# Decay heads: the diagonal block transposed as two 64-row tiles, the value products moved to the middle of every second slot

**Trace summary.** The page is one execution under the profiler, slowest core; times in us unless marked ns, Lnnn a source line. Parts: engine busy times, 40 slices in busy tenths (PEclk is TensorE's granted clock), DMA queues, the critical chain, the costliest instruction groups (busy, mean ns, idle before and its releaser), DMA issues. The chain is left out here.

```text
span 3161.3 us, 47974 instructions
## 1 busy us (share of the span) xinstructions
PE 2785.7 (88%) x15761; PEld 1689.4 (53%) x15761; DVE 1916.0 (61%) x4248; ACT 1543.3 (49%) x2936; POOL 972.3 (31%) x1386
## 2 busy tenths in 40 slices
PE   8999999999997199997896199997869999988879
PEld 3444444444445089986553089987435554534543
DVE  7678888788726844443555844443866663527852
ACT  4257777777761055453212055453435654345644
POOL 4322222222201144453001144453364442111021
PEclk9999999999998599998998599999879999998989
DMA  8722222222214143433003134433354442200001
GB/s 291 236 62 64 78 70 64 76 72 64 74 42 152 41 93 84 98 74 71 23 0 115 45 91 85 100 72 76 108 133 110 106 108 76 53 1 0 0 7 47
DMA packets 185015, 249.79 MB, mean 79 GB/s; under 512 B 40905, under 2 KB 129737, under 8 KB 184801
## 3 DMA queue, kind: packets, MB, share of 16 engines
q1 hardware_dynamic: 153024, 212.12, 22.7%
q0 software_dynamic: 30720, 33.98, 6.8%
q10 hardware_dynamic: 1056, 1.02, 0.1%
HBM read 154.49 MB, written 90.92 MB: 78 GB/s over the span
## 5 line engine op out<-in xcount | busy, mean ns | idle before, releaser
L2058 DVE CUSTOM_DVE_ANT_0 s0Ah_SD<-s0Ah_ps_s,s0Ah_table 128x1024 f32<-128x1024 f32 x512 | 608.0, 1223 | 148.9 <-PE s0Ah_ps_s L2116 147.3
L2082 ACT ACTIVATE s0Ah_PM<-s0Ah_ps_x 128x512 f32<-128x512 f32 x1024 | 529.6, 601 | 186.7 <-PE s0Ah_ps_x L2141 97.3
L2116 PE MATMUL s0Ah_ps_s<-s0Ah_plus_k,s0Ah_plus_q 48*128 48x512 f32 x1024 | 408.5, 459 | 1.0 <-DVE s0Ah_mx L2058 0.5
L2038 POOL TENSOR_TENSOR s0Ah_DG<-s0Ah_SD,s0Ah_mx 128x128 f32<-128x128 f32 x512 | 205.1, 401 | 547.5 <-DVE s0Ah_mx L2058 547.5
L2116 PEld LDWEIGHTS s0Ah_ps_s<-s0Ah_plus_k,s0Ah_plus_q 48*128 48x128 f32 x1024 | 160.8, 185 | 239.5 <-DVE s0Ah_mx L2058 154.9
L2161 PE MATMUL s0Ah_ps_v<-s0Ah_PM,s0A_V 128*17 128x512 f32 x2048 | 271.9, 603 | 0.0
L2141 PE MATMUL s0Ah_ps_x<-s0Ah_plus_q,s0Ah_plus_k 50*128 50x512 f32 (+3 forms) x640 | 236.3, 386 | 0.0
L2339 DVE CUSTOM_DVE_ANT_0 s4Ch_SD<-s4Ch_ps_s,s4Ch_table 128x264 f32<-128x264 f32 x448 | 168.2, 429 | 83.6 <-PE s4Ch_ps_s L2420 81.1
L2141 PE MATMUL s0Ah_ps_x<-s0Ah_minus_q,s0Ah_minus_k 50*128 50x512 f32 (+3 forms) x640 | 218.5, 389 | 0.0
L2368 ACT ACTIVATE s4Ch_PM<-s4Ch_ps_x 128x512 f32<-128x512 f32 (+1 forms) x256 | 131.1, 564 | 113.8 <-PE s4Ch_ps_x L2447 113.7
L2150 PE MATMUL s0Ah_ps_x<-top_ident,s0Ah_DG 128*128 128x128 f32 x512 | 168.6, 329 | 0.0
(11 more groups left out here) (461 smaller groups left out, 6658.5 us busy)
## 6 DMA issues: line engine op xcount, KB each, us to landing
s1W_raw_w<-in_L_ffn_w SPq DMA_DIRECT2D x16, 1024.0 KB
s3W_raw_w<-in_L_ffn_w SPq DMA_DIRECT2D x16, 1024.0 KB
s0A_parts<-s0Ap_sp_top SPq DMA_DIRECT2D x24, 512.0 KB
s0A_parts<-s0Ap_sp_rest SPq DMA_DIRECT2D x24, 512.0 KB
s0Ah_plus_q<-s0A_parts SPq DMA_DIRECT2D x64, 128.0 KB, 2.6
s0Ah_plus_k<-s0A_parts SPq DMA_DIRECT2D x64, 128.0 KB, 3.0
s0Ah_minus_q<-s0A_parts SPq DMA_DIRECT2D x64, 112.0 KB, 2.6
s0Ah_minus_k<-s0A_parts SPq DMA_DIRECT2D x64, 112.0 KB, 2.8
```

The costliest lines, as they stand in the source:

```text
L2038: nc.gpsimd.tensor_tensor(DG[p % 3][:, r * TB + t, :], SD[i % NSD][:, t * P:(t + 1) * P], mx[p % 3][:, r * TB + t:r * TB + t + 1].to_broad ...
L2058: nc.vector.tensor_tensor_reduce(SD[i % NSD][:, :], ps_s[i % 2][:, :, :].rearrange("p a n -> p (a n)"), table[:, (TB - 1 - t) * P:(TB - 1 ...
L2082: nc.scalar.activation(PM[n % NPB][:, :], ps_x[u % NX][:, :], ACT.Exp).then_inc(e_ok, 1)
L2116: x = nc.tensor.matmul(ps_s[i % 2][:, half, :], q[at(r), t * P:(t + 1) * P], k[at(r), half * GT:(half + 1) * GT], start=True, stop=True)
```

**Old kernel.**

| what | value |
| --- | --- |
| median of three runs | 3158.85 us |
| profiled execution, its own time | 3163.12 us |
| its span | 3161.3 us |
| TensorE matmuls busy | 2785.7 us (88%) |
| VectorE busy | 1916.0 us (61%) |
| ScalarE busy | 1543.3 us (49%) |
| VectorE's decay pass (L2058) | 512 x 1223 ns |
| exponentials (L2082) | 1024 x 601 ns |
| diagonal transposes (L2150) | 512 x 329 ns |

**Computes.**

```python
scores = jnp.einsum('bhqd,bhkd->bhqk', qh, k_rec) / math.sqrt(d)
t = jnp.arange(s, dtype=jnp.float32)
decay = jnp.exp(-LAMBDA_DECAY * jnp.abs(t[:, None] - t[None, :]))
scores = scores * decay[None, None, :, :]
attn = jax.nn.softmax(scores, axis=-1)
out = jnp.einsum('bhqk,bhkd->bhqd', attn, v_rec)
```

**Patch.** The slot begins with the half that holds the diagonal block ("turn" 0) and then takes the other ("turn" 1). The transpose of the diagonal block is two transposes of 64 rows and 64 output columns each: one after turn 0, on the row half of the shifted scores, the other at the end of the slot, on the other row half; the second waits for the first by a semaphore. The value products of every odd slot move from its end to the place after the first of these transposes. Both exponentials of a slot wait for the end of the slot's last matmul, where each waited for its own half.

```diff
--- before.py
+++ after.py
@@ -1952,16 +1952,19 @@
     ones_ok, zero_ok = ph.sem("ones_ok"), ph.sem("zero_ok")
     s_mm, m_ok, dg_ok = ph.sem("s_mm"), ph.sem("m_ok"), ph.sem("dg_ok")
     x_mm, e_ok, pv_mm, ov_ok = ph.sem("x_mm"), ph.sem("e_ok"), ph.sem("pv_mm"), ph.sem("ov_ok")
-    nr_ok, table_ok = ph.sem("nr_ok"), ph.sem("table_ok")
+    nr_ok, table_ok, near_mm = ph.sem("nr_ok"), ph.sem("table_ok"), ph.sem("near_mm")
     N = NP * U
     OD, OS = OD
     at = lambda r: slice(r * 64, r * 64 + SROW)
     with_m = lambda r: slice(r * 64, r * 64 + MROW)
 
-    def use_of(i, half):
+    def use_of(i, turn):
 
         turns = min((i + TURN) // U + 1, NP)
-        return 2 * i + half + turns
+        return 2 * i + turn + turns
+
+    def turn_of(t, half):
+        return half ^ (t // G)
 
     def turn_use(p):
         return 2 * max(p * U - TURN, 0) + p if p else 0
@@ -2074,9 +2077,9 @@
                 nc.scalar.activation(NM[:, :], ps_x[u % NX][0:U, 0:P], ACT.Copy, scale=-1.0).then_inc(e_ok, 1)
 
             def exps(i):
-                for half in range(2):
-                    u, n = use_of(i, half), 2 * i + half
-                    act.wait_ge(x_mm, START + u + 1)
+                act.wait_ge(x_mm, START + use_of(i, 1) + 1)
+                for turn in range(2):
+                    u, n = use_of(i, turn), 2 * i + turn
                     if n >= NPB:
                         act.wait_ge(pv_mm, START + (n - NPB) // 4 + 1)
                     nc.scalar.activation(PM[n % NPB][:, :], ps_x[u % NX][:, :], ACT.Exp).then_inc(e_ok, 1)
@@ -2125,10 +2128,10 @@
                     pe.wait_ge(e_ok, START + u + 1 - NX)
                 nc.tensor.transpose(ps_x[u % NX][0:U, 0:P], mx[p % 3][:, :], ident[:, :]).then_inc(x_mm, 1)
 
-            def shifted(i, half):
+            def shifted(i, turn):
                 p, t, r = i // U, i % U // 2, i % 2
-                u = use_of(i, half)
-                if half == 0 and i % U == 0:
+                u, half = use_of(i, turn), turn_of(t, turn)
+                if turn == 0 and i % U == 0:
                     pe.wait_ge(minus_in[p % 2], LOADS * (p // 2 + 1))
                     pe.wait_ge(rows_in[p % 2], ROWS * (p // 2 + 1))
                 if u >= NX:
@@ -2140,22 +2143,26 @@
                     if lo < hi:
                         x = nc.tensor.matmul(bank[:, lo:hi], k[with_m(r), t * P:(t + 1) * P],
                                              q[with_m(r), half * GT + lo:half * GT + hi], start=True, stop=True)
-                if cut == after:
+                if turn == 1:
                     x.then_inc(x_mm, 1)
 
-            def diagonal(i):
+            def diagonal(i, z):
+
                 p, t, r = i // U, i % U // 2, i % 2
-                u = use_of(i, t // G)
+                u = use_of(i, 0)
+                at_z = slice(z, z + P // 2)
+                lo = t % G * P + z
                 pe.wait_ge(dg_ok, START + p * U + 2 * t + 2 - r)
-                nc.tensor.transpose(ps_x[u % NX][:, t % G * P:(t % G + 1) * P], DG[p % 3][:, r * TB + t, :],
-                                    ident[:, :]).then_inc(x_mm, 1)
+                return nc.tensor.transpose(ps_x[u % NX][:, lo:lo + P // 2], DG[p % 3][at_z, r * TB + t, :],
+                                           ident[at_z, at_z])
 
             def values(p, t):
                 for r in range(2):
                     n = 2 * p + r
                     for half in range(2):
-                        j, w = 2 * r + half, 4 * (p * TB + t) + 2 * r + half
-                        pe.wait_ge(e_ok, START + use_of(2 * (p * TB + t) + r, half) + 1)
+                        j, turn = 2 * r + half, turn_of(t, half)
+                        w = 4 * (p * TB + t) + 2 * r + turn
+                        pe.wait_ge(e_ok, START + use_of(2 * (p * TB + t) + r, turn) + 1)
                         if t == 0:
                             pe.wait_ge(ov_ok, START + p)
                         x = nc.tensor.matmul(ps_v[j * 32:j * 32 + HD + 1, :], V[:, n // H, n % H, t, :],
@@ -2176,17 +2183,18 @@
                 ahead = i + AHEAD
                 if (i + TURN) % U == 0 and (i + TURN) // U < NP:
                     turned((i + TURN) // U)
-                diag = i % U // 2 // G
-                for half in range(2):
-                    if ahead < N:
-                        score(ahead, half)
-                    shifted(i, half)
-                    if half == diag and diag == 0:
-                        diagonal(i)
-                if diag == 1:
-                    diagonal(i)
+                near, far = i % 2 * 64, (1 - i % 2) * 64
+                if ahead < N:
+                    score(ahead, 0)
+                shifted(i, 0)
+                diagonal(i, near).then_inc(near_mm, 1)
                 if i % 2 == 1 and i >= 3:
                     values((i - 3) // U, (i - 3) % U // 2)
+                if ahead < N:
+                    score(ahead, 1)
+                shifted(i, 1)
+                pe.wait_ge(near_mm, START + i + 1)
+                diagonal(i, far).then_inc(x_mm, 1)
             values(NP - 1, TB - 1)
 
 
```

**Outcome.** The edit cost 2.9% of the run time.

The kernel became slower: 3252.69 us (median of 9 runs, 3248.36 to 3267.43) against 3160.51 us (10 runs of the kernel before in the same series). The ratio is 1.0291, with a 95% interval of 1.0262 to 1.032: 92 us more, where the forecast was 70 us more. The loss lies in this stage: its exponentials start from 171.4 to 929.2 us in the profiled execution before, and from 171.0 to 1044.6 us in the one after.

The account below looks back on a forecast made before the run. TensorE bounds the decay heads at 2.82 us a pair; after the change a 3.17 us score-buffer loop would. 241 x 0.35 + 15 x 0.13 = 86 us at most, 70 likeliest: 3229 us, range 3165 to 3265.

Parts of the forecast that it names:

- TensorE bounds the stretch before: Decay heads before the change: TensorE sets a pair of slots at 2.82 us; VectorE needs 2 x 1.23, ScalarE's exponentials 2.07.
- the score buffers close the longest loop: Odd slots, two score buffers: second score half, VectorE, release, next first half, half transpose, values sum to 3.17 us, 0.35 above before.
- ScalarE's loop is clearly shorter: Odd slots, three banks: the loop through both exponentials, waiting for the slot's end, takes 2.95 us, second to 3.17 us.
- 86 us worked out: Whole decay stage: 241 pairs lose 0.35 us and the last 15 pairs 0.13 us, 86 us at most.
- the discount of 16 us: Last step of the sum: TensorE's gain may shorten the loop's steps, so 70 us is likeliest, where 86 was the most.
- the pair of 2.82 us: Decay heads before the change: a pair of slots takes 2.82 us on TensorE, 256 times.
- TensorE saves 0.26 us a pair: Diagonal transposes: two 64-row ones run beside work on the other row half, saving half of 0.26 us per slot.
- the way to the other side: Row halves overlap so well that the pair falls to VectorE's 2.6 us, 56 us less, 3103 us; chance of faster 0.13.

**Why the prediction was right, and where its sizes were off.**

**The main cause.** The value products were put between the two halves of a score, and between the exponentials and the shifted half that needs their bank. TensorE issues in order, scores have two buffers and shifted scores three banks. So two loops close through every odd slot (a loop leads from the filling of a buffer, through the engine that empties it, back to the next filling, with all that stands between in TensorE's queue), and each holds the values' 0.98 us. The pair of slots became 0.376 us longer on average, 96 us over 256 pairs, against 92 us measured. With the values put back at the end of the slot, and nothing else changed back, the kernel took 3174.87 us in place of 3252.69 (3160.51 before the change); with both loops shortened (the second score half issued ahead of the values, and exponentials over 128 of 512 columns) and the values and the split transposes left as changed, it took 3128.35 us.

**That TensorE bounds the stretch before: right.** The prediction held TensorE for the engine that sets the pace of this stage. Its records covered 600 of 600 us in the middle of the stage; after the change they cover 542, with the gaps where it waits for VectorE and ScalarE.

**That the score buffers close the longest loop: right in form, a little short in size.** The prediction summed 3.17 us: score half, VectorE's pass, release, first score half, half a transpose, values. With ScalarE's loop shortened, by exponentials over a quarter of the columns, this loop alone took 3.24 us. One term was short: 0.10 us here, of which the others gave back some 0.04. The mis-sized term is the second score half: 0.39 us were taken for it, as it lasts when it follows another half; behind the values it lasts 0.49 us, with 0.53 us to the start of VectorE's pass (612.75 to 613.28). The counter-test is the kernel with the values in the middle, but one whole transpose and separate waits of the exponentials: there a whole transpose in this loop made the pair 3.50 us and the kernel 3285.21 us.

**That ScalarE's loop is clearly shorter: wrong in size.** The prediction gave it 2.95 us and held it for second. With the score half issued ahead of the values, so that only ScalarE's loop was left, the clean pair took 3.11 us. Two exponentials with the release of the bank took 1.14 us, not 1.10; the shifted half and the small transpose 0.43, not 0.34; and the last shifted half up to ScalarE's start 0.56 us, not 0.49 and 0.04. In the kernel after, the score buffer lets TensorE go on at 614.56, and ScalarE's bank would have done so at about 613.35 + 1.14 = 614.49: two waits 0.07 us apart. That is why opening the score loop alone gave back 13 us, which is within the uncertainty, and opening ScalarE's alone 31 us, but both 124 us.

**The sum: 92 us measured, 86 us worked out, 70 us forecast.** The step that was off is the last one, the discount of 16 us because TensorE's gain "may shorten the steps in the loop". The steps are latencies of other engines and the values themselves, and none became shorter. That the sum without the discount comes within 6 us is luck in part, since two other errors nearly cancelled: the pair of 2.82 us was taken for all pairs, where the average before is 2.95 us, and the loop of 3.17 us for the average after, which is 3.32 us, because clean pairs take 3.24 to 3.30 us and one pair of eight, where a new pair of heads begins, 3.80 us.

**That TensorE saves 0.26 us a pair: for half of the pairs.** The 2.82 us of before hold only for the four of eight tiles whose diagonal block lies in the second half of the columns, where the transpose ends the slot. In the other four it stood in the middle of the slot, and there a clean pair of the kernel before took 3.02 us, from values to values:

```profile
508.81 1.05 PE L2161 MATMUL s0Ah_ps_v<-s0Ah_PM,s0A_V 128*17 128x512 f32 x8
...
511.83 1.05 PE L2161 MATMUL s0Ah_ps_v<-s0Ah_PM,s0A_V 128*17 128x512 f32 x8
```

With both loops shortened (the second score half ahead of the values, short exponentials) a clean pair of either kind takes 2.77 us, with TensorE busy 595 of 600 us:

```profile
620.77 1.05 PE L2169 MATMUL s0Ah_ps_v<-s0Ah_PM,s0A_V 128*17 128x512 f32 x8
...
623.54 1.05 PE L2169 MATMUL s0Ah_ps_v<-s0Ah_PM,s0A_V 128*17 128x512 f32 x8
```

That is 0.25 us less than the one kind of pair and 0.05 us less than the other, 0.13 us on average. The transpose at the end of the slot is issued together with the next slot's score half (both at 613.08 in the kernel after), while the one in the middle still takes 0.15 us ahead of the values (612.82 to 612.97, in the kernel with the second score half issued ahead of the values) where a whole one took 0.26. In the last slots, where no scores stand beside the rest, the pair fell by 0.34 us, from 2.81 us (912.22 to 915.03) before to 2.47 us (875.25 to 877.72) with both loops shortened. What sets the 2.77 us, and how much of this the shorter exponentials bring, was not tried.

**That the pair falls to 2.6 us, the way to the other side: it did not.** It would have needed both loops open; even then the clean pair stays at 2.77 us and the average at 2.82 us. The 2.6 us were called VectorE's need, but two passes of 1.23 us, as the rows of before have them, are 2.46 us.

The Trainium skill, page TensorEngine Tiling (Array Packing), section PSUM Bottleneck, says that tiling speeds up TensorE but not the emptying of PSUM, which may then be the limit. The traces agree in part. With the split transposes and the values at the end of the slot, TensorE waited 45.8 us in 600 for banks that ScalarE's exponentials empty, where the kernel before had no such wait. But the joint wait of the exponentials came in with the split, and the two were not tried apart; and most of this case's loss comes from the place of the values, not from a faster TensorE.

**What to carry to other kernels.**

Before a long block of work is moved inside an in-order queue, follow each double buffer once around: from the last write into it, through the engine that empties it, to the next write, and add what now stands between in the queue. A block that stands between the two halves of one tile lengthens that loop by its whole duration (here 0.98 us), and busy shares do not warn of it: in the kernel after, TensorE's records covered 90% of the stretch, VectorE's 72% and ScalarE's 68%. If two loops close at nearly the same time, an experiment that opens one shows little (here 13 or 31 us of 124); open both before judging either.

**What the hardware showed that was not expected.**

In the profiled execution of the kernel after, the granted clock fell from 1.00 to 0.50 (2.4 to 1.2 GHz) at about 990 us and stayed there until the stage's end. This is the stretch of the last 30 slots, which have no scores ahead. Just before the fall TensorE began to stand still 0.65 us in every pair, waiting for ScalarE (before the shifted halves of 986.48 and 989.60); up to 980 us, with scores still being made, that gap was some 0.3 us (0.29 ahead of 976.22) and the clock 1.00. The stretch before the fall, and the one after it (after the busy times: the granted clock, the DMA share, GB/s):

```profile
900.00:980.00 80.00, 72.26 (x507) 33.08 (x506) 57.46 (x98) 54.32 (x107) 20.39 (x51) 1.00 0.19 52
990.00:1046.00 56.00, 49.69 (x208) 18.85 (x208) 0.00 (x0) 26.52 (x50) 0.00 (x0) 0.50 0.01 3
```

A pair there takes 4.56 us (1020.34 to 1024.90) against 3.12 us just before the fall (985.26 to 988.38), so some 56 / 4.56 = 12 pairs lose 1.44 us each, 18 us. The profiled execution took 3273.71 us, 21 us over the median, with a mean granted clock over the whole span of 0.927 against 0.937 in the run of the median. Whether the median holds a part of this loss is not shown, since a mean over the span does not say where the clock fell: in the kernel with the second score half ahead of the values the clock fell to 0.50 too, at about 989 us among its last slots, after gaps of 0.64 to 0.66 us (ahead of 982.66, 985.80 and 988.92), in an execution of 3235.23 us that lies 4 us below the median of that kernel and has a mean clock of 0.936. The kernel before has no such gaps in its last slots and kept 1.00 there.
